# Seven filling matmuls at the borders of a dense layer are left out

**Trace summary.** One profiled execution on the slowest core, in us unless ns is written; L12 is line 12 of the kernel. 1 busy time (PEld: TensorE's weight loads), 2 busy tenths in 40 slices (PEclk: granted clock), 3 DMA queues, 4 the chain that ended last, 5 costly groups with the idle time before them and its releaser, 6 DMA issues.

```text
span 698.0 us, 11512 instructions
## 1 busy us (share of the span) xinstructions
PE 668.9 (96%) x4350; PEld 616.0 (88%) x4350; DVE 495.0 (71%) x1178; ACT 389.9 (56%) x707; POOL 15.6 (2%) x29
## 2 busy tenths in 40 slices
PE   6998999999999989989999999999999999999994
PEld 5898999999999979979888898889998888888894
DVE  5988778595777876559773697638697646866483
ACT  3433736546474646337664765647585747656561
POOL 1000000000000000010000000000000000000000
PEclk9999999999999999999999999999999999999998
DMA  8834253453726343136432054203563311452001
GB/s 314 289 123 178 103 217 136 180 212 128 275 94 239 136 181 135 69 136 242 160 117 88 14 210 165 107 18 137 204 243 136 136 69 55 169 204 83 3 1 46
DMA packets 15119, 100.43 MB, mean 144 GB/s; under 512 B 2484, under 2 KB 2784, under 8 KB 5856
## 3 DMA queue, kind: packets, MB, share of 16 engines
q1 hardware_dynamic: 11888, 89.18, 35.6%
q0 software_dynamic: 1936, 9.86, 3.6%
q10 hardware_dynamic: 1248, 0.74, 0.4%
HBM read 98.96 MB, written 0.81 MB: 143 GB/s over the span
## 4 chain that ended last, share of the span: by engine, by line
issue 65%; PE 25%; DVE 5%; ACT 2%; DMA 1%; POOL 1%; ACTq 0%; DVEq 0%; POOLq 0%
PE bank L1173 7%; PE bank L1175 7%; PE bank L1174 7%; PE bank L1267 3%; PE bank L1310 2%; DVE w_lo L704 1%; DMA iota<-in_iota 1%; POOL rs_out L352 1%; DVE prod L763 1%; DVE elu L865 0%; ACT elu L448 0%; ACT elu L453 0%; DVE elu L822 0%; PE bank L1251 0%; ACT w_hi L397 0%
## 5 line engine op out<-in xcount | busy, mean ns | idle before, releaser
L704 DVE TENSOR_TENSOR w_lo<-raw,w_hi 128x2304 fp32r<-128x2304 f32 (+3 forms) x62 | 149.5, 2414 | 21.6 <-ACT w_hi L397 19.3
L397 ACT ACTIVATE w_hi<-raw 128x2304 fp32r<-128x2304 f32 (+3 forms) x78 | 156.9, 2032 | 7.6 <-PE bank L1175 7.5
L1173 PE MATMUL bank<-act_hi,w_hi 128*128 128x256 f32 (+2 forms) x384 | 114.4, 298 | 3.6 <-DVE act_lo L730 3.1
L1173 PE MATMUL bank<-w_hi,hid_hi 128*128 128x384 f32 (+1 forms) x328 | 112.6, 343 | 0.7 <-DVE hid_lo L1100 0.7
L1173 PE MATMUL bank<-w_hi,act_hi 128*128 128x384 f32 x312 | 108.8, 349 | 2.8 <-ACT h_nat L422 1.4
L1175 PE MATMUL bank<-w_hi,hid_lo 128*128 128x384 f32 (+1 forms) x328 | 110.0, 335 | 0.0
L1174 PE MATMUL bank<-w_lo,hid_hi 128*128 128x384 f32 (+1 forms) x328 | 109.8, 335 | 0.0
L1174 PE MATMUL bank<-act_lo,w_hi 128*128 128x256 f32 (+2 forms) x384 | 108.3, 282 | 0.0
L1175 PE MATMUL bank<-act_hi,w_lo 128*128 128x256 f32 (+2 forms) x384 | 108.2, 282 | 0.0
L1175 PE MATMUL bank<-w_hi,act_lo 128*128 128x384 f32 x312 | 105.2, 337 | 0.0
L1174 PE MATMUL bank<-w_lo,act_hi 128*128 128x384 f32 x312 | 105.2, 337 | 0.0
(11 more groups left out here) (146 smaller groups left out, 934.9 us busy)
## 6 DMA issues: line engine op xcount, KB each, us to landing
raw<-in_slabs SPq DMA_DIRECT2D x72, 1152.0 KB, 5.2
av<-in_avec POOLq DMA_DIRECT2D x8, 768.0 KB, 4.5
bias<-dist_dram POOLq DMA_DIRECT2D x1, 2304.0 KB, 10.0
raw<-in_slabs SPq DMA_DIRECT2D x2, 672.0 KB, 4.0
res<-in_x SPq DMA_DIRECT2D x2, 384.0 KB, 3.7
av<-in_a POOLq DMA_DIRECT2D x1, 768.0 KB, 4.7
out<-v_nat SPq DMA_DIRECT2D x2, 384.0 KB, 2.4
raw<-in_slabs SPq DMA_DIRECT2D x2, 312.0 KB, 3.2
```

Of the source, the lines that this page charges most:

```text
L397: nc.scalar.activation(w_hi[0:rows, r, 0:n], raw[0:rows, r, 0:n], ACT.Copy)\
L704: nc.vector.tensor_tensor(w_lo[0:rows, r, 0:n], raw[0:rows, r, 0:n], w_hi[0:rows, r, 0:n].bitcast(F32), ALU.subtract)\
L1173: nc.tensor.matmul(to, a_hi, b_hi, start=start, stop=False)
```

**Timings so far.**

- time, median of 3: 700.42 us (699.74 to 702.36)
- the profiled execution's own time: 699.65 us
- its span: 698.0 us
- mean granted TensorE clock: 0.992
- TensorE matmul busy: 668.9 us, 96%
- VectorE busy: 495.0 us, 71%
- ScalarE busy: 389.9 us, 56%
- identity matmuls in the whole span: 114 records of 0.271 to 0.275 us

**Task.**

```python
h = x
for i in range(4):
    nx = t5_layer_norm(h, ln1[i])
    q, k, v = nx @ attn_q[i], nx @ attn_k[i], nx @ attn_v[i]   # 12 heads of 64
    attn = softmax(q k^T + bias)
    h = h + (attn v) @ attn_o[i]
    nx = t5_layer_norm(h, ln2[i])
    y = relu(nx @ ffn_wi[i]) @ ffn_wo[i]          # inner width 96
    if i in (1, 3):
        y = y + moe_ffn(nx, gate_w, moe_w1, moe_w2)
    h = h + y
return t5_layer_norm(h, ln_f)
```

**Change tried.** The two calls of `keep_busy` in the transformer loop are left out: three matmuls ahead of a dense layer's last product, and four ahead of the first product of the layer behind it. In two rounds of the loop this makes 14 matmuls. The calls of `keep_busy` ahead of the loop stay.

```diff
@@ -1425,8 +1425,6 @@
 
                     low = lambda m_: lambda k: pe.wait_ge(act_lo_ready, m_ * KC + (k + 1))
 
-                    if par == 1:
-                        keep_busy(4)
                     low_part(p0)
                     r = slot(it, p0)
                     by_features(bank[0][:, 0:N], r, 0, P, ready=low(m), chunks=early)
@@ -1572,8 +1570,6 @@
                                             cwx[:, b, k * P:(k + 1) * P], ident[:, :])
                                         if b == NB - 1 and k % 2 == 1:
                                             last.then_inc(cwT_full, 1)
-                    if par == 0:
-                        keep_busy(3)
                     pe.wait_ge(base_lo_ready, ly + 1)
                     low_part(WO_POS[par])
                     if par == 1:
```

**Predicted.** Bound by a chain: ScalarE rounds a tile, VectorE forms its remainder, TensorE waits for it. Removing 3.8 us of TensorE work returns 3.8 us of idle time, sum 0 us: 700.3 us, range 698.8 to 703.5.

**After the run.** The kernel needs nearly the same time, 0.45% more.

With the seven matmuls left out of each round of the loop the kernel took 704.68 us (median of 9, 701.81 to 706.26); the kernel before, timed beside it, took 700.52 us (median of 9, 699.74 to 704.17). The ratio of the times is 1.0045, with a 95% interval of 1.0024 to 1.0066: the kernel is slower by 0.2 to 0.7%. The middle of that lies within the 0.5% that the prediction gave most of its chance, but the median lies above the predicted range, which ended at 703.5 us. The profiled execution took 705.54 us, with a span of 703.6 us against 698.0; it is one of the slower of the nine, and the profiled one of before (699.65 us) was among the fastest, so the 5.6 us between the spans are more than the usual loss.

The account below looks back on a forecast made before the run.

Parts of the forecast that it names:

- The removed work is off the path: In two dense layers, 1.89 us of TensorE work each, 3.8 us in all, comes back as idle time; sum 0 us.
- The idle stretches are too short for the clock to fall: TensorE's new idle stretches in each dense layer, 1.17 and 1.36 us, are each shorter than 2 us without work.
- the one fall that it had seen: Clock at 0.81, 0.50 and 0.83 from 10 to 16 us, after TensorE had no work from 8 to 10 us.
- the strongest rival: Thin stretch costs the full clock in each dense layer, adding 3.4 to 7 us; slower by over 0.5% had chance 0.12.
- the two holes: TensorE's waits for hid_lo and act_lo without fillers, 1.17 and 1.36 us idle, with some 3.3 us between.
- The price of a fall: One clock fall takes 1.7 us of full-clock work; two dense layers with one or two each add 3.4 to 7 us.

**Why the prediction failed.**

The kernel became slower by 0.45% (ratio 1.0045, interval 1.0024 to 1.0066) because TensorE's clock now falls to its lower level at the border between a dense layer and the next, in some rounds and executions and not in others; in the profiled execution the two borders took 15.48 and 17.95 us instead of 14.31, at mean clocks of 0.89 and 0.71.

- **The removed work is off the path (right).** The prediction said that 3.8 us of filling matmuls would come back as 3.8 us of idle time, because VectorE sets when TensorE goes on. It was 3.1 us: at full clock TensorE was busy for 12.58 us of a border with the fillers and 11.02 without, 1.56 us less and not 1.89, because the rows of each group of fillers overlap the matmul ahead of them; the waits became 1.00 and 1.19 us, and not 1.17 and 1.36. That changes nothing in the time. An execution of the changed kernel had a border at full clock that took 14.32 us, where it took 14.31 with the fillers. With only the four behind the dense layer left out, the kernel took 700.69 us against 701.18 (ratio 0.9995, 0.9979 to 1.0012).
- **The idle stretches are too short for the clock to fall (wrong, the step that failed).** The prediction took the one fall that it had seen, behind a stretch of 2 us without any work (in a wait of 3.89 us), as the measure, and set 1.17 and 1.36 us against it; so it put the clock's cost at nothing, named the fall as the strongest rival and gave slower by over 0.5% a chance of 0.12. In the changed kernel the clock fell to its lower level at both borders of the profiled execution. The prediction said that its fall was the one place in the trace of before where the clock falls. It isn't. The same trace has this, between 66 and 76 us:

```profile
66.00:68.00 2.00, 0.42 (x3) 0.10 (x1) 0.66 (x2) 1.07 (x3) 0.00 (x0) 1.00 1.00 329
68.00:70.00 2.00, 1.66 (x9) 1.67 (x10) 1.03 (x2) 1.51 (x4) 0.00 (x0) 0.82 0.84 323
70.00:72.00 2.00, 2.00 (x8) 2.00 (x7) 1.72 (x3) 1.50 (x5) 0.00 (x0) 0.50 0.03 13
72.00:74.00 2.00, 1.47 (x7) 1.15 (x5) 1.29 (x2) 0.64 (x2) 0.00 (x0) 0.83 0.00 0
```

  There the idle time was 1.92 us. The 40 slices of the page hide it: the clock row shows a 9 for all but the last slice. Stretches of 2 us over the whole span would have shown it. The prediction named the waits of 0.65 and 0.21 us that stood beside the new ones already, but it counted nothing for them. Ahead of the fall at 388 us stood 0.65, 0.21 and 1.00 us of idle time, with TensorE busy for 2.19 of the 4 us.
- **Which of the two holes counts.** The prediction treated both alike. With the three ahead of the last product left out alone, the kernel took 703.26 us (ratio 1.0039, 1.0025 to 1.0054), with the four alone 700.69. Without the three, a hole of 1.00 us follows close behind two short waits of the product ahead (0.65 and 0.21 us); the 1.19 us ahead of act_lo stand apart. That it is this clustering which makes the difference is the likely reading, but no run changed the distance alone. In the profiled execution of the changed kernel the low clock lasted from about 579 to 589 us and covered the second hole as well; that the missing four lengthen such a fall is likely but wasn't isolated, as 703.26 us and the 703.36 us of the changed kernel beside it can't be told apart.
- **The price of a fall (near in size, given too small a chance).** The rival in the prediction priced a fall at 1.7 us, and two layers with one or two falls each at 3.4 to 7 us. The borders with a fall took 1.15, 1.17, 2.17 and 3.64 us more than 14.31, 2.0 us on average. But not every pass has one: in the three profiles of kernels with nothing in the place of the three, 4 of 6 passes of the border had a low clock; it was none of 2 with 8x8 matmuls there (0.77 us of idle time instead of 1.00), and none of 4 with the three as they were. At 4 of 6, two passes lose 2.7 us on average, near the 0.44 and 0.45%, some 3 us, by which the changed kernel was slower; six passes are few, so this is a rough check. The measured median of 704.68 us lies at the lower end of the rival's 704 to 707 us.
- **The instructions alone don't help; that it is TensorE's activity is likely.** With 14 matmuls of the same number and place, but 8x8 instead of 128x128, the kernel took 703.70 us (ratio 1.005, 1.0032 to 1.0069). The only profile of that kernel had the clock at 1.00 at both borders, so the place of its loss wasn't seen. What speaks for the clock in all of them is its mean over each execution: 0.992 and 0.990 on average for the kernels with the three full fillers (the one before, and the one without the four), 0.984 to 0.986 for the three kinds without them, thin ones among these. A rival by which a restart after each wait costs something in itself, in proportion to the fillers left out, gives 4/7 of the loss to the four, 2.4 us or a ratio of 1.0034; the measured interval for them ends at 1.0012. By the loss of 0.45% it would be 1.0026, outside too. And a border with all seven gone but the clock at 1.00 took 14.32 us against 14.31, where that rival wants 2.1 us more.

The Trainium skill, in "TensorE: Matmul & The Clock Gate", says under "What's actually happening" that a clock gate halves TensorE's clock by how busy it has been of late, and that its activity window is free-running, so that transitions move from run to run. The traces agree that the falls move, and show nothing of the window itself: with the three left out alone, a hole of 1.00 us at the same place left the clock at 1.00 over the border in one round and brought it to a mean of 0.79 in the other. The same page's table under "Why this matters for your kernels" warns of idle gaps between bursts of matmuls, and the gap that it names is longer than any at this border. By that row no border here would lose its clock. The measurement differs and decides: the clock fell behind gaps of which the longest was 1.00 us.

**What to carry to other kernels.**

A filling matmul that ended ahead of the wait it covers was free here, and taking it out saved nothing; what three of the seven held up was the clock of the matmuls behind them. Ask where TensorE's waits cluster, and not only which is the longest (the likely reading here): look at the granted clock in stretches of 2 us rather than in the page's 40 slices, and where one hole of a cluster is filled (three matmuls here), others may stay open. As the same code had a fall in one pass and none in the other, one profile can't acquit a kernel: compare the mean clocks and the times of several executions.

**What the runs showed of the hardware.**

- The clock fell to the lower level with TensorE busy more than half of the 4 us ahead (2.19 us), and the longest single gap at 1.00 us.
- The same gaps gave either clock. In the changed kernel profiled again, TensorE was idle for 0.65, 0.21 and 1.00 us at both borders, and the clock was 1.00 throughout one and 0.89 on average at the other.
- A fall cost nothing where another engine set the pace. In the kernel before, the clock fell at 69 us, and the next first product (L1173) started at 74.88 after 1.41 us of idle time; in the changed kernel it didn't fall there, and the idle time ahead of that product was 2.97 us:

```profile
68.34 0.44 PE L1244 MATMUL bank<-ident,srcrow 128*128 128x128 f32 x2 [1.92 <-ACT elu L448]
74.88 0.44 PE L1173 MATMUL bank<-w_hi,act_hi 128*128 128x384 f32 x1 [1.41 <-ACT h_nat L422]
```

```profile
69.20 0.44 PE L1244 MATMUL bank<-ident,srcrow 128*128 128x128 f32 x2 [1.92 <-ACT elu L448]
75.74 0.44 PE L1173 MATMUL bank<-w_hi,act_hi 128*128 128x384 f32 x1 [2.97 <-ACT h_nat L422]
```

  Between the two products lie 6.54 us in both. At another place it did cost: with the seven as 8x8 matmuls, the clock fell at 248 us behind a single wait of 1.82 us, and the stretch from the product behind that wait to the next wait (for e_sb) took 10.00 us, against 8.43 in the kernel before, where the clock held behind a wait of 1.81 us.
